# Graph attention with residual and norm: word packing, masks, banks and own-row loads of the first head rearranged

## What was changed

Six masks are made by DVE with a comparison (two ahead of the maxima, one ahead of the scale factors, three in steps 0 to 2), none by ACT ahead of the exponentials; ACT's table for Exp is asked for sooner by an instruction on a spare tile. Row words are packed in step 0 (was 3), column words in step 1 (was 4), spread in step 2 (was 4), and TensorE attends from step 4 (was 6). Late projections use four PSUM banks in turn, two of them the banks of s_ps[1], with banks 2 and 3 for the last four tiles. The own rows are loaded after raw tiles 28, 30, 43, 45, 47, 47 and get their bias in steps 20, 21, 27, 28, 30, 31. In head 0 ACT and POOL make five words, at 24, 30, 36, 41, 45, instead of fourteen; DVE makes the others.

```diff
@@ -24,9 +24,9 @@
 SIXTEEN = (2, 5, 8, 11, 14, 16, 19, 22, 25, 28, 31, 33, 36, 39, 42, 45)
 SEVENTEEN = (2, 4, 7, 10, 13, 16, 18, 21, 24, 27, 30, 32, 35, 38, 41, 44, 46)
 EIGHTEEN = (2, 4, 7, 9, 12, 14, 17, 19, 22, 24, 27, 29, 32, 34, 37, 39, 41, 43)
-FOURTEEN = (3, 7, 11, 15, 19, 22, 25, 28, 31, 34, 37, 40, 43, 46)
-
-POOL_TILES = (FOURTEEN, SIXTEEN, SEVENTEEN, SIXTEEN, SEVENTEEN, SIXTEEN, SEVENTEEN, EIGHTEEN)
+FIVE = (24, 30, 36, 41, 45)
+
+POOL_TILES = (FIVE, SIXTEEN, SEVENTEEN, SIXTEEN, SEVENTEEN, SIXTEEN, SEVENTEEN, EIGHTEEN)
 DVE_TILES = tuple(tuple(k for k in range(TILES) if k not in tiles) for tiles in POOL_TILES)
 FIRST = 3
 PROJECTS_AT = tuple(k for k in range(FIRST, 46) if k % 7 in (3, 6))
@@ -39,17 +39,29 @@
 VALUES_OF = tuple((EARLY + j,) + tuple(i for i in range(EARLY) if EARLY_STEPS[i] == j) for j in range(LATE))
 VALUES_AT = tuple(i for step in VALUES_OF for i in step)
 PLACE_OF = tuple(VALUES_AT.index(k) for k in range(TILES))
-BANK_OF = tuple(k % PS_H if k < EARLY + LEADING else PS_H // 2 + k % 2 for k in range(TILES))
+LATE_BANKS = (2, 3, 4, 5)
+LAST_BANKS = (2, 3)
+
+
+def bank_of(k):
+
+    q = k - EARLY - LEADING
+    if q < 0:
+        return k % PS_H
+    return LAST_BANKS[k % 2] if k >= TILES - 4 else LATE_BANKS[q % len(LATE_BANKS)]
+
+
+BANK_OF = tuple(bank_of(k) for k in range(TILES))
 DVE_REST_EVERY = 4
 TAKES_FIRST, TAKES_AFTER = 11, 5
 YS = 4
-MASKS_FIRST = 3
-ATTENDS_FROM, ATTENDS_UNTIL = 6, 45
+DVE_MASKS = 6
+ATTENDS_FROM, ATTENDS_UNTIL = 4, 45
 WORDS_AHEAD = 6
 EDGE = 9
 PLACE_FIRST_AT = 30
-S_WORDS_AT = 5
-SPREAD_AT = 4
+S_WORDS_AT = 3
+SPREAD_AT = 2
 RAW_FREE_AT = 44
 FEW = RING - RAW
 def den_groups():
@@ -68,8 +80,8 @@
 
 
 DEN_GROUPS = den_groups()
-OWN_AFTER = (26, 28, 36, 38, 44, 46)
-BIASED_AT = (18, 19, 23, 24, 28, 29)
+OWN_AFTER = (28, 30, 43, 45, 47, 47)
+BIASED_AT = (20, 21, 27, 28, 30, 31)
 OWN_SLOTS = 2
 PLACE_AT = 34
 WARMING = 16
@@ -123,7 +135,7 @@
 
 def masks_by(j):
 
-    return min(TILES, MASKS_FIRST + 1 + 7 * j // 4)
+    return min(TILES, DVE_MASKS + 7 * j // 4)
 
 
 def dens_for(m):
@@ -187,6 +199,7 @@
     moments, spread = sb("moments", [P, RT, 2, 6]), sb("spread", [P, RT, 2])
     std, rstd, shift = sb("std", [P, RT]), sb("rstd", [P, RT]), sb("shift", [P, RT])
     eps, step, spare = sb("eps", [P, 1]), sb("step", [P, 1]), sb("spare", [P, 1])
+    spare_act = sb("spare_act", [P, 1])
     h_bound, inv_bound, h_scale = sb("h_bound", [P, 1]), sb("inv_bound", [P, 1]), sb("h_scale", [P, 1])
     part_max, all_max = sb("part_max", [P, STATS]), sb("all_max", [P, STATS])
     top = sb("top", [STATS, 1])
@@ -236,7 +249,8 @@
 
     acc = [ctx.enter_context(nc.psum_tensor(f"acc{k}", [P, BANKS, 512], f32)) for k in range(2)]
     s_ps = [ctx.enter_context(nc.psum_tensor(f"s_ps{k}", [P, 1024], f32)) for k in range(2)]
-    ps_h = [acc[BANK_OF[k] // BANKS][:, BANK_OF[k] % BANKS, :] for k in range(TILES)]
+    h_banks = [acc[k // BANKS][:, k % BANKS, :] for k in range(PS_H)] + [s_ps[1][:, k * 512:(k + 1) * 512] for k in range(2)]
+    ps_h = [h_banks[BANK_OF[k]] for k in range(TILES)]
     ps_s = [s_ps[k // 2][:, k % 2 * 512:k % 2 * 512 + 2 * SC] for k in range(PS_S)]
     ps_wa = s_ps[1][:, 0:(KB + 1) * SC].rearrange("p (k s) -> p k s", s=SC)
     ps_top = s_ps[1][0:STATS, 0:P]
@@ -262,7 +276,7 @@
     sums_set, args_set, exps_set, halves_set, words_packed, g_scaled = (
         sem("sums_set"), sem("args_set"), sem("exps_set"), sem("halves_set"), sem("words_packed"), sem("g_scaled"))
     den_set, dens_led, dens_split = sem("den_set"), sem("dens_led"), sem("dens_split")
-    masks_made = sem("masks_made")
+    masks_made, masks_compared = sem("masks_made"), sem("masks_compared")
     s_spread, s_placed = sem("s_spread"), sem("s_placed")
     rows_turned, rows_out, rows_stored, s_loaded = sem("rows_turned"), sem("rows_out"), sem("rows_stored"), sem("s_loaded")
     scaled, leads_split, rests_split = sem("scaled"), sem("leads_split"), sem("rests_split")
@@ -282,6 +296,13 @@
     def rows_of(b):
         return range(b * PER_BANK, (b + 1) * PER_BANK)
 
+    def wait_mask(engine, i):
+
+        if i < DVE_MASKS:
+            engine.wait_ge(masks_compared, i + 1)
+        else:
+            engine.wait_ge(masks_made, i - DVE_MASKS + 1)
+
     with nc.Block() as block:
 
         @block.sync
@@ -296,7 +317,7 @@
 
             def load_raw(i):
                 if i >= RAW:
-                    sp.wait_ge(masks_made, i - RAW + 1)
+                    wait_mask(sp, i - RAW)
                 sp.dma_start(raw[:, i % RAW, :], adj_tiles[VALUES_AT[i]]).then_inc(raw_loaded[i % RAW], 16)
 
             def store_own(k):
@@ -326,8 +347,9 @@
             sp.dma_start(bias_row[:, :], t["b"].broadcast_to([P, F_OUT])).then_inc(bias_loaded, 16)
             for i in range(TILES):
                 load_raw(i)
-                if i in OWN_AFTER:
-                    load_own(OWN_AFTER.index(i))
+                for k in range(RT):
+                    if OWN_AFTER[k] == i:
+                        load_own(k)
 
             sp.wait_ge(rows_out, 1)
             sp.dma_start(t["s_rows"], s_rows[:, :]).then_inc(rows_stored, 16)
@@ -392,6 +414,9 @@
                     pe.wait_ge(h_out, holder + 1)
                 elif holder is not None:
                     pe.wait_ge(scaled, PLACE_OF[holder] + 1)
+                elif BANK_OF[i] >= PS_H:
+                    pe.wait_ge(rows_out, 1)
+                    pe.wait_ge(all_set, 1)
                 x = x_parts(i)
                 for kb in range(KB):
                     if i == 0:
@@ -502,7 +527,7 @@
                 if freed_by(n):
                     act.wait_ge(tiles_done, freed_by(n))
                 if h == 0 and slot_of(n) >= FEW:
-                    act.wait_ge(masks_made, TILES)
+                    act.wait_ge(masks_made, TILES - DVE_MASKS)
                 nc.scalar.activation(word[:, slot_of(n), :], s_sb[:, h % 2, :], ACT.Relu,
                                      bias=neg_r_word[:, tile_at(h, m), h:h + 1]).then_inc(excess_set, 1)
 
@@ -563,15 +588,14 @@
                 if taken < EARLY and i >= (TAKES_FIRST + taken if taken < FIRST else min(PROJECTS_AT[taken - FIRST] + TAKES_AFTER, TILES - 1)):
                     take_h(taken)
                     taken += 1
-            act.wait_ge(step_set, 1)
-            for i in range(MASKS_FIRST):
-                make_mask(i)
+            act.wait_ge(step_set, 2)
+            nc.scalar.activation(spare_act[:, :], eps[:, :], ACT.Exp)
             act.wait_ge(args_set, 1)
             nc.scalar.activation(s_expo[:, :], s_arg[:, :], ACT.Exp, scale=ALPHA - 1.0).then_inc(exps_set, 1)
             act.wait_ge(args_set, 2)
             nc.scalar.activation(g[:, :, :].rearrange("p t h -> p (t h)"), r_arg[:, :], ACT.Exp, scale=ALPHA).then_inc(exps_set, 1)
             nc.scalar.activation(r_expo[:, :], r_arg[:, :], ACT.Exp, scale=1.0 - ALPHA).then_inc(exps_set, 1)
-            masks, seen = MASKS_FIRST, 0
+            masks, seen = DVE_MASKS, 0
             for j in range(LATE):
                 for m in values_of_step(j):
                     lead_values(m)
@@ -611,7 +635,7 @@
                             act.wait_ge(heads_added, h - 1)
                         take_sums(h - 1)
                 lift(h, held)
-            nc.scalar.activation(spare[:, :], eps[:, :], ACT.Sqrt, bias=eps[:, 0:1])
+            nc.scalar.activation(spare_act[:, :], eps[:, :], ACT.Sqrt, bias=eps[:, 0:1])
             act.wait_ge(heads_added, HEADS - 1)
             for b in range(BANKS):
                 act.wait_ge(banks_done, b + 1)
@@ -668,6 +692,10 @@
                 nc.vector.tensor_tensor(y[:, m % YS, :, :], own,
                                         scaled_g[:, i, :].unsqueeze(2).broadcast_to([P, HEADS, DH]), ALU.mult).then_inc(scaled, 1)
 
+            def compare_mask(i):
+                dve.wait_ge(raw_loaded[i % RAW], slot_count(i, RAW))
+                nc.vector.tensor_scalar(mask[:, VALUES_AT[i], :], raw[:, i % RAW, :], 0, None, ALU.is_gt, saturate=False).then_inc(masks_compared, 1)
+
             def add_bias(k):
                 dve.wait_ge(own_loaded[k % OWN_SLOTS], slot_count(k, OWN_SLOTS))
                 dve.wait_ge(bias_loaded, 16)
@@ -679,7 +707,7 @@
                 if freed_by(n):
                     dve.wait_ge(tiles_done, freed_by(n))
                 if h == 0:
-                    dve.wait_ge(masks_made, m + 1 if slot_of(n) < FEW else TILES)
+                    wait_mask(dve, m if slot_of(n) < FEW else TILES - 1)
                 nc.vector.scalar_tensor_tensor(
                     out=word[:, slot_of(n), :], in0=s_ps[h % 2][:, 0:ROWS], scalar=r_word[:, k, h:h + 1],
                     in1=mask[:, k, :], op0=ALU.max, op1=ALU.mult).then_inc(dve_words, 1)
@@ -767,19 +795,24 @@
                 dve.wait_ge(words_packed, 2)
                 nc.vector.tensor_scalar(neg_r_word[:, :, :], r_word[:, :, :], -1.0, None, ALU.mult).then_inc(words_packed, 1)
 
+            compare_mask(0)
```

(10 more changed lines are left out.)

## The computation

```python
h = (x @ W.T + b).reshape(N, H, DH).transpose(1, 0, 2)      # N 6144, H 8, DH 64, 512 inputs
a = einsum('hnd,hdk->hnk', h, aw)
scores = leaky_relu(a[:, :, 0][:, :, None] + a[:, :, 1][:, None, :], 0.2)
mask = (adj > 0)[None, :, :]
p = softmax(where(mask, scores, -1e9), axis=2); p = where(mask, p, 0.0)
out = einsum('hij,hjd->hid', p, h).transpose(1, 0, 2).reshape(N, 512)
return layernorm(x + out)        # eps 1e-5, over the last axis
```

## Baseline

| | |
|---|---|
| time, median of 3 (range) | 426.41 us (425.07 to 428.01) |
| profiled execution: its time, span of the slowest core | 428.52 us, 426.5 us |
| spans of the eight cores | 418.3 to 426.5 us |
| busy of the span: PE, DVE, ACT, POOL | 86%, 80%, 82%, 77% |
| word on DVE (L683) | x253, 1003 ns mean |
| word on ACT (L506, L512), on POOL (L855) | x131, 937 + 937 ns, 1571 ns mean |
| mask on ACT (L496) | x48, 923 ns mean |
| projection matmuls (L400) | x576 (12 a tile), 395 ns mean |
| raw adjacency load | x48, 384 KB, 5.1 us to landing |

### Its profile

How to read it: one execution, slowest core, us unless ns; L and a number is a source line. 1 busy time by engine, 2 the same in 40 slices (tenths; PEclk the granted TensorE clock), 3 DMA queues, 4 the chain that set the end, 5 groups by cost and what they waited for, 6 DMA issues and landing times.

```text
span 426.5 us, 12967 instructions; the slowest of 8 cores (418.3 to 426.5 us)
## 1 busy us (share of the span) xinstructions
PE 367.2 (86%) x5633; PEld 281.8 (66%) x5633; DVE 342.8 (80%) x467; ACT 350.7 (82%) x480; POOL 328.5 (77%) x276
## 2 busy tenths in 40 slices
PE   6899999969999869849878988889989889798781
PEld 2565554435555544525778978889989889797781
DVE  2367998687565645554999999999999999999865
ACT  4555777987989957384899999999999999999953
POOL 2564993455867756397699999999899999999971
PEclk9969999988999997998999999998999999999987
DMA  7978996684697493610401001001001010000003
GB/s 185 304 179 181 243 278 209 174 235 134 187 244 201 144 238 120 177 47 2 139 2 40 3 3 40 2 3 40 2 3 40 2 41 3 2 3 3 2 2 148
DMA packets 19175, 42.69 MB, mean 100 GB/s; under 512 B 2176, under 2 KB 2224, under 8 KB 19120
## 3 DMA queue, kind: packets, MB, share of 16 engines
q1 hardware_dynamic: 19120, 41.88, 35.4%
HBM read 39.23 MB, written 2.65 MB: 98 GB/s over the span
## 4 chain that ended last, share of the span: by engine, by line
ACT 35%; PE 28%; POOL 19%; DMA 7%; issue 5%; DVE 3%; SPq 1%; POOLq 0%; DVEq 0%; ACTq 0%
PE acc L400 19%; ACT word L506 15%; POOL word L855 14%; ACT word L512 12%; PE acc L450 4%; DMA raw<-adj_t_dram 4%; ACT mask L496 2%; PE acc L452 2%; DMA x_in<-x_t_dram 2%; POOL place L865 2%; POOL place L860 2%; ACT sums L553 1%; PE s_ps L382 1%; ACT place L546 1%; DMA x_biased_dram<-res 1%
## 5 line engine op out<-in xcount | busy, mean ns | idle before, releaser
L450 PE MATMUL acc<-place,word 128*128 128x130 f16 x2304 | 214.1, 222 | 43.5 <-POOL word L855 27.6
L450 PEld LDWEIGHTS acc<-place,word 128*128 128x128 bf16 x2304 | 204.3, 99 | 54.0 <-POOL word L855 30.6
L683 DVE SCALAR_TENSOR_TENSOR word<-s_ps,r_word,mask 128x768 f32<-128x768 f32 x253 | 236.7, 1003 | 1.8 <-ACT s_sb L517 1.8
L855 POOL TENSOR_TENSOR word<-word,mask 128x768 f32<-128x768 f32 x131 | 201.9, 1571 | 28.5 <-ACT word L512 27.0
L452 PE MATMUL acc<-place,word 128*128 128x65 f16 x2304 | 211.9, 194 | 0.0
L452 PEld LDWEIGHTS acc<-place,word 128*128 128x128 f16 x2304 | 203.6, 99 | 3.0 <-issue 0.4
L400 PE MATMUL acc<-w_parts,place 128*128 128x512 f16 x576 | 139.6, 395 | 3.8 <-DVE w_parts L689 1.9
L506 ACT ACTIVATE word<-s_sb,neg_r_word 128x768 f32<-128x768 f32 x131 | 122.2, 937 | 0.9 <-PE acc L452 0.9
L512 ACT ACTIVATE word<-word,r_word 128x768 f32<-128x768 f32 x131 | 122.0, 937 | 0.5
L400 PEld LDWEIGHTS acc<-w_parts,place 128*128 128x128 f16 x576 | 55.0, 101 | 68.4 <-issue 9.6
L865 POOL TENSOR_TENSOR place<-y,place 128x512 f16<-128x512 f32 x48 | 56.2, 1184 | 32.8 <-ACT place L546 32.8
(11 more groups left out here) (91 smaller groups left out, 147.5 us busy)
## 6 DMA issues: line engine op xcount, KB each, us to landing
raw<-adj_t_dram SPq DMA_DIRECT2D x48, 384.0 KB, 5.1
x_in<-x_t_dram SPq DMA_DIRECT2D x48, 256.0 KB, 5.2
s_sb<-s_rows_dram SPq DMA_DIRECT2D x7, 384.0 KB, 3.6
res<-x_dram SPq DMA_DIRECT2D x6, 256.0 KB, 6.1
out_dram<-res SPq DMA_DIRECT2D x6, 256.0 KB, 2.2
place<-w_t_dram SPq DMA_DIRECT2D x4, 256.0 KB, 6.1
place<-w_n_dram SPq DMA_DIRECT2D x1, 1024.0 KB, 11.6
x_biased_dram<-res SPq DMA_DIRECT2D x4, 256.0 KB, 3.0
```

The lines of the kernel that those rows point to most:

```text
L450: nc.tensor.matmul(out, hi[:, i * P:(i + 1) * P], v, start=m == 0 and place == 0, stop=False, skip_group_check=True)
L683: nc.vector.scalar_tensor_tensor(out=word[:, slot_of(n), :], in0=s_ps[h % 2][:, 0:ROWS], scalar=r_word[:, k, h:h + 1], in1=mask[:, k, :], ...
L855: nc.gpsimd.tensor_tensor(tile, tile, mask[:, tile_at(h, m), :], ALU.mult).then_inc(pool_words, 1)
```

## A guess before measuring

From 208 to 416 us DVE, ACT and POOL are nearly always busy, so what counts is how much sooner that stretch starts. Sum: 426.4 - 8 (idle time won) + 2 (earlier start) = 420.4 us, range 414.5 to 426.5.

## Measured

The kernel now needs 3.5% more time.

The changed kernel took 440.97 us (median of 4, 440.21 to 443.53) against 426.25 us before: a ratio of 1.0352, 95% interval 1.0297 to 1.0408. It is slower by 3.5%, where 420.4 us was forecast. The profiled execution took 440.21 us; its slowest core spans 438.4 us, 11.9 us more than the slowest core of before.

The account below looks back on a forecast made before the run.

Parts of the forecast that it names:

- the earlier start: TensorE meets its first attention tile after five projections instead of seven; some 2 us behind at 97 us, adding 2 us.
- late adjacency tiles: Between 145 and 192 us: POOL's remainders, 11.7 us of TensorE's waits, come late as ACT idles 7.25 us for the tile.
- The own rows moved behind the adjacency tiles: Between 145 and 192 us: loading own rows at the last tiles helps win 8 of TensorE's 11.4 idle us.
- 2 us were expected to be left: ACT's hold ahead of adjacency tiles: one remains, one step long instead of two, put at 2 us of ACT.
- room for nine words and six masks: DVE, under 60% busy between 145 and 192 us, has room for nine more words; ACT makes six masks fewer.
- Four banks: Late projections: four banks give nothing, since no projection waits for a bank.
- The strongest way to slower: Own rows 4 and 5 hold DVE at steps 30 and 31, front loses more: end at 430 us; slower given 0.08.

## Afterwards

### Why the prediction was wrong

**The main cause.** The change lets TensorE attend (multiply words with values) from step 4 instead of step 6. The last column of each value, its share of the denominator, is not written with the value but in groups of mostly five values, after the last value of the group is scaled, and TensorE can't use a value without it. With the earlier start four groups end with a value that is made in the very step in which TensorE first needs the group (steps 9, 12, 15 and 18). There TensorE idles for the whole way from its own projection over DVE, ACT and POOL, 3.15, 2.39, 2.39 and 2.39 us. With nothing changed but the ends of the groups, so that each ends at least a step ahead, the kernel took 425.9 us instead of 441.0, as long as the kernel before (0.9988 of it, 0.9962 to 1.0013). That one edit gives back the 15 us lost, and steps 9 to 20 fall from 54.61 to 37.41 us.

**The step that failed.** The prediction put the earlier start at 2 us: TensorE would be "some 2 us behind at 97 us", because it meets its first attention tile after five projections instead of seven, and the cost would end there. The delay at that place was right: step 6 was scaled at 99.71 us where the kernel before scaled it at 97.62 us. But the start also sets the lead of every value over its use. Set back to step 6, with all else of the change kept, the kernel took 416.2 us (0.9742 of before, 0.968 to 0.9805): the term that was put at 2 us measured some 25 us. 15 us of it are the four groups. The other 10 us or so begin with the group of values 3 to 7, which TensorE needs in step 6 and which ends in step 5, behind six words of DVE: in the kernel with the better groups it idled 4.43 us there; with that group cut in two the time fell by another 4.7 us to 421.2, and with the words spread over two steps instead, by 3.1 us to 422.8. What is left between 421.2 and 416.2 us was not taken apart by a run; by the medians of the eight cores, steps 0 to 9 still took 4.4 us more than with attention from step 6, and steps 20 to 31 4.0 us more.

**What was overlooked in the profile.** The largest wait of TensorE in the kernel before was for POOL's remainders, 11.7 us between 66 and 208 us. The prediction read this sum as the wait between 145 and 192 us, where it was 10.2 us, and put all of it down to late adjacency tiles. With the late adjacency tiles mended alone, by moving the own rows behind them, 3.0 us were left between 145 and 192 us, but 7.3 us between 66 and 208 us (the first line is the kernel before, 145 to 192 us, the second the kernel with the own rows moved alone, 66 to 208 us; who waited, for whom, us in total, times, longest):

```profile
PE acc L450 <- POOL place L865: 10.2, 4, 3.9
...
PE acc L451 <- POOL place L866: 7.3, 5, 2.4
```

So late adjacency tiles were not the whole of it. In the changed kernel the same releaser stands for a second reason: the number of steps between a value and its use. How much of the wait before was due to it, no run shows. That needed no trace but a table of steps from the schedule's own functions: the slack of the four groups was 2, 2, 1 and 1 steps before and 0 after. The Trainium skill, in "Perfetto Trace Analysis", section Optimization Strategy, advises to find the gaps between slices of the engine that matters and then what instruction updates the semaphore that it waits for. The trace agrees here: the gap of step 9 ends at 116.78 us, right behind POOL's two group instructions (116.19 us, 0.50 us), and the other three end inside such a pair (at 132.64 us in the pair of 132.27 us), not behind a word. The profile puts these waits down to the remainder just ahead of the pair; that it was the group is shown by the run that moved only the groups.

**The idle time cost more than itself, on some cores.** On the slowest core, after the idle 3.15 us ending at 116.78 us, the twelve matmuls of the next projection spanned 5.24 us, and after 2.39 us ending at 132.64 and at 160.19 us they spanned 4.29 and 4.05 us, against 2.75 us in undisturbed steps. The windows of the changed kernel around two idle times, that of step 6 (4.42 us, ending at 100.62 us) and that of step 9, show it (busy time of each engine, granted clock, DMA share, GB/s):

```profile
98.00:104.50 6.50, 3.88 (x19) 2.00 (x20) 3.31 (x4) 3.92 (x7) 3.64 (x5) 0.57 0.78 229
114.50:123.00 8.50, 6.22 (x29) 2.98 (x30) 1.39 (x2) 2.10 (x5) 2.60 (x4) 0.60 0.31 111
```

A mean of 0.57 to 0.60 is mostly time at 1.2 GHz, the lower level, where the kernel before held 1.00 from 105 to 116 us. On this core the steps after 9, 12, 15 and 18 took 17.2 us more than before: 10.3 us are the four gaps and 5.3 us the slower projections (2.49, 1.54 and 1.30 us over 2.75); the rest of 1.6 us was not taken apart. The other steps between 9 and 20 took 3.2 us less, which leaves 14.0 us. The Trainium skill, in "TensorE: Matmul & The Clock Gate", section HAM oscillation — how this bites in real kernels, describes a kernel whose bursts of matmuls, parted by waits for DMA, each start again at the low clock. The trace agrees with it for three of these four gaps; after the one that ended at 147.25 us the granted clock was 1.00 from 146 to 151 us. All eight cores had the same four gaps, but only three of them lost the clock at three gaps, and took 54.4 to 54.6 us for steps 9 to 20; the other five lost it at one, and took 49.8 to 50.1 us. What decides between the two is not shown.

**What was right, and what was luck.** The own rows moved behind the adjacency tiles were put at 8 us, and with this part alone the kernel took 417.1 us, 0.9797 of before (0.9748 to 0.9845), a gain of 9.5 us. TensorE's busy time between 145 and 192 us rose from 35.6 to 43.8 us of 47. ACT's waits for adjacency tiles fell from 13.8 us to 4.8 us, where 2 us were expected to be left. In the changed kernel steps 20 to 31 took 8.15 us less on the slowest core, but that this meets the 8 us is luck: by the medians of the eight cores they took 4.3 us less in the changed kernel and 10.5 us less with the own rows alone, so some 6 us of this gain were lost again in the changed kernel. DVE did have room for nine words and six masks: with attention from step 6 and all of them on DVE the kernel was at least as fast as with the own rows alone. Four banks gave nothing that shows; they were not tried apart.

**The strongest way to slower was named wrongly.** It spoke of own rows that hold DVE in steps 30 and 31; DVE waited 0.4 us for one. A late store of the row words, which made ACT wait 4.2 us ahead of head 1, looked like a second loss; with these words stored and loaded ahead of the last own rows that wait was gone, but the time was 440.2 us (1.032 of before, 1.0239 to 1.0401), no difference that can be measured. ACT then idled 3.24 us for its last value instead, until 218.59 us.

**The sum, by runs.** From 426.6 us, own rows last take 9.5 us off (417.1); the packing, masks, words and banks with attention from step 6 another 0.9 us, within what is uncertain (416.2); attention from step 4 with groups that end in time adds 9.7 us (425.9); the old groups add 15.1 us (441.0). The 0.9 us hide two larger parts, by the medians of the eight cores: steps 0 to 20 took 5.4 us less than with the own rows alone, steps 20 to 31 3.6 us more. One thing stays open there: on the slowest core of every kernel with the moved packing, masks and words, the step after step 25 took 9.2 to 11.5 us, with own rows last alone 4.9 us. The word of tile 36 and a mask that is needed a step sooner stand ahead of the group of that step on ACT and POOL; this wasn't tried.

### What to carry to other kernels

When a consumer is started earlier in a fixed schedule, write down for every datum the step that makes its last part and the step that first needs it, and take parts that are made in groups (denominators, flags, batched copies) by the last member of the group. A slack of zero steps costs the whole way through the other engines, each time (here 2.39 to 3.15 us at four steps), and on some cores TensorE's clock on top. When one part of a change gives what was forecast and the sum still moves the other way, compare the steps one by one between the two traces: the long ones show where to look for the cause, and an edit that moves nothing else shows it.

### What the runs showed of the hardware

The packing of the column words was dearer before than the operations themselves need. In the kernel before (timeline of DVE, then of POOL at the same time):

```profile
85.04 1.28 DVE L648 TENSOR_SCALAR r_arg<-r_expo 128x384 f32<-128x384 f32 x1
87.61 1.19 DVE L656 TENSOR_SCALAR r_word<-r_expo 128x384 f16<-128x384 f32 x1
...
84.60 1.51 POOL L865 TENSOR_TENSOR place<-y,place 128x512 f16<-128x512 f32 x1 [0.90 <-ACT place L546]
87.16 2.60 POOL L865 TENSOR_TENSOR place<-y,place 128x512 f16<-128x512 f32 x2 [1.05 <-ACT place L546]
```

In the changed kernel, where POOL was idle at that time but for one remainder (80.66 us, 1.12 us):

```profile
80.30 0.35 DVE L672 TENSOR_SCALAR r_arg<-r_expo 128x384 f32<-128x384 f32 x1
80.69 1.31 DVE L675 TENSOR_SCALAR r_lead<-r_arg 128x384 int32<-128x384 int32 x1
82.89 0.38 DVE L680 TENSOR_SCALAR r_word<-r_expo 128x384 f16<-128x384 f32 x1
```

The same instruction on 128x384 elements takes 0.35 us beside an idle POOL and 1.28 us beside a working one, and the one instruction that met POOL's remainder in the changed kernel (L675, to r_lead) took 1.31 us where it had taken 0.36 beside an idle POOL. The Trainium skill, in "SBUF — State Buffer", section Who interferes with whom, says that DVE and GpSimd share a pair of ports, and that where an instruction of each needs it, the one that issues first has it for its whole length while the other is blocked. The trace agrees, as the long instructions end 0.2 us after POOL's (86.32 us after 86.11 before, 82.00 after 81.78 in the changed kernel). So packing sooner did make packing cheaper, by some 1.5 us of DVE for the column words (85.04 to 89.96 us before, 80.30 to 83.67 us after), but in the changed kernel TensorE waited for DVE's words and scaled values only 3.6 us, and for POOL's remainders 23.5 us.

A mask by DVE's comparison took 0.55 us where ACT's took 0.92 us, for the same 128x768 tile.
